# Four-layer transformer on one core: norm, routing and attention without fences between them, first projections beside the ranks, statistics, adds and the final store in other stages

## Chip, core and metric

The kernel runs on one core of a Trainium2 chip. The metric is device microseconds of one execution, and lower is better. The engines are named as in the profile: PE is the matmul engine (PEld its weight loads), DVE the vector engine, ACT the scalar engine, POOL the GpSimd engine, and SP issues most transfers. Each engine runs its own instruction stream in order and waits on semaphores.

## What is computed

Four layers run over x, 2048 tokens of 128 values in fp32 (8 sequences of 256). Each layer adds an attention branch and a feed-forward branch of the same normalized rows:

```python
xn = _layernorm(x, axis=-1)
x = x + _L0_attn_ref(xn, ...) + _L0_ffn_ref(xn, ...)
xn = _layernorm(x, axis=-1)
x = x + _L1_attn_ref(xn, ...) + _L1_ffn_ref(xn, ...)
xn = _layernorm(x, axis=-1)
x = x + _L2_attn_ref(xn, ...) + _L2_ffn_ref(xn, ...)
xn = _layernorm(x, axis=-1)
x = x + _L3_attn_ref(xn, ...) + _L3_ffn_ref(xn, ...)
return x
```

- Attention 0, 1 and 3 are softmax attention with 16 heads of 8 values (1 is causal). Attention 2 has one head of 128 with relative positions; it first applies an RMS norm to xn.
- Feed-forward 0 routes each token to one of 14 experts, 1 to two of 8 (after an RMS norm of its own, and it adds its own input xn as a skip), 2 lets each of 16 experts choose 32 tokens per sequence, and 3 is an attention with a residual, a second layer norm and one of 8 experts per token.

## The kernel before

x stays in SBUF as 16 tiles of 128 tokens. The program is a list PHASES of 19 phases that every engine walks through: setup, then norm, route, attention and sorted for layers 0 and 1; norm, top, norm (RMS), relative for layer 2; norm, fold, attention, norm (of z), route, sorted for layer 3. Behind every phase stands `fence` (L290 and the line behind it): the engine drains, adds one to phase_end, and waits until all four compute engines have.

- **norm**: DVE takes bn_stats and bn_aggr of 16 tiles (L305, L310), works out 1/sigma (`rs`, by way of one ACT square root), DVE and ACT write the normalized tiles, PE transposes them into four PSUM banks (L417), and DVE and ACT copy two banks each into xT (L366, L393). PE runs matmuls without use (L300) beside the statistics.
- **route m**: PE multiplies each xT tile by the router weights (L1051), DVE picks experts, PE counts ranks with 17 matmuls (L982, L985), and DVE's rank chain (`rank_dve`, L1010 to L1042) turns them into `place`, the row each token goes to. Route 1 (m=1) also makes the RMS scale (L1903 to L1911, with ACT's L1136), adds the skip on POOL (L1149), scales xn on ACT (L1140), and has two chosen experts and an ACT exponential (L1143). Route 2 belongs to layer 3; its DVE ends with x += z (L1094).
- **attention a**: 8 batches of 256 tokens (16 in the last attention). The queries and keys of a batch are projected by PE (L449), taken out of PSUM by DVE with the bias (`project_dve`), and then split into three bf16 parts in Z by `split`: w=0 is the query half, w=1 the key half. For batch 0 POOL splits w=1 and DVE w=0; all later batches are POOL's. Then PE transposes Z (`T`, L594), DVE and ACT copy the transposes, PE makes scores (`S1`, L612), DVE takes maxima, and so on in an order written out by hand. POOL also scatters rows to sorted_in in DRAM between its splits (L1438).
- **sorted m**: SP loads tiles of 128 sorted rows, PE, DVE and ACT run the expert on each, POOL scatters the results to token_out (L1450), SP reads them back in four quarters (L1252), and DVE adds them to x (L1357, L1360, L1363, L1368).
- Behind the last fence SP stores x with one transfer (L1973).

Of the kernel before, what the change touches and what calls it, by code (L numbers as in the profile page):

```python
# [56 lines left out]
def build(nc, packs, x_in, out, sorted_in, token_out, stop=99):  # L57
    with ExitStack() as ctx:
# [46 lines left out]
        stored = sem("stored")  # L105
        cleared = [sem(f"cleared{m}") for m in range(3)]
# [8 lines left out]
        skip_added = sem("skip_added")  # L115
# [16 lines left out]
        pool_done = sem("pool_done")  # L132
        pe_out = sem("pe_out")
# [142 lines left out]
        router1 = sb("router1", [P, L1E])  # L276

# [24 lines left out]
        def norm_dve(dve, own, c, src, dst, rms, eps, affine):  # L302
            g = nc.vector
            for t in range(TILES):
                own.inc(g.bn_stats(stats[:, t, :], src[:, t, :]))  # L305
                if t % 4 == 1:
                    dve.sem_inc(pulse, 1)  # L307
            own.wait(dve)
            for t in range(TILES):
                own.inc(g.bn_aggr(mv[:, t, :], stats[:, t, :]))  # L310
                if t % 8 == 1:
                    dve.sem_inc(pulse, 1)
            own.wait(dve)
            if rms:
                own.inc(g.tensor_tensor(nt[:, :], mv[:, :, 0], mv[:, :, 0], ALU.mult))
                own.wait(dve)
                own.inc(g.tensor_tensor(nt[:, :], nt[:, :], mv[:, :, 1], ALU.add))
# [44 lines left out]
        def copy_T(g, q, affine):  # L362

            dst = xT[:, 512 * q:512 * q + 512]
            if affine is None:
                g.tensor_copy(dst, ring[:, q, :])  # L366
            elif affine[1] is None:
                g.tensor_scalar(dst, ring[:, q, :], affine[0], None, ALU.mult)
            else:
                g.tensor_scalar(dst, ring[:, q, :], affine[0], affine[1], ALU.mult, ALU.add)  # L370

        def norm_act(act, c, src, dst, rms, affine):
# [16 lines left out]
            for q in (0, 2):  # L389
                act.wait_ge(pe_out, c["pe_out"] + q + 1)  # L390
                dst = xT[:, 512 * q:512 * q + 512]
                if affine is None:
                    nc.scalar.activation(dst, ring[:, q, :], ACT.Copy)  # L393
                elif affine[1] is None:
                    nc.scalar.activation(dst, ring[:, q, :], ACT.Identity, scale=affine[0])
                else:
                    nc.scalar.activation(dst, ring[:, q, :], ACT.Identity, scale=affine[0], bias=affine[1])
            c["pe_out"] += 4

        def norm_pe(pe, c, dst):  # L400
            for k in range(6):
# [43 lines left out]
        def project_qk_pe(pe, a, b):  # L445
            A, own_b = layer_of(a, b)
            for t in range(TPB):
                at = (2 * own_b + t) * P
                ins = nc.tensor.matmul(bank7[:, t * SEQ:(t + 1) * SEQ], xT[:, at:at + P], A["w"][:, 0:2 * P],  # L449
                                       start=True, stop=True)  # L450
# [10 lines left out]
        def project_dve(dve, a, b):  # L461
# [328 lines left out]
        def attention_dve(dve, own, a):  # L790
# [95 lines left out]
        def attention_act(act, a):  # L886
# [45 lines left out]

            project_act(act, a, 0, bank6)
            T(0, 0)
# [362 lines left out]
        def sorted_dve(dve, own, c, m):  # L1297
# [54 lines left out]
            if m == 0:  # L1352
                bias_dve(dve, own, c)
# [872 lines left out]
```

## Time and profile before

| | before |
|---|---|
| time, median of 3 runs | 1129.42 us (1129.41 to 1130.93) |
| profiled execution, its own time | 1131.54 us |
| its span | 1129.6 us |
| mean granted PE clock | 0.908 of full speed |
| busy: PE, DVE, ACT, POOL | 919.3, 766.2, 635.7, 382.5 us |

The span is what the trace covers; the time has 1.9 us around it. No engine is busy for the whole span, so the shares are averages over phases with different limits. The granted clock is given as a share of 2.4 GHz; 0.50 is 1.2 GHz. A row of the time order reads: start, busy time, engine, line, operation, output and inputs, count of merged instructions, and in brackets the idle time of the engine ahead of it with what ended it.

### The profile page before, as it was taken

The numbers are of one execution on the slowest core, as the hardware profiler recorded it, in microseconds if no ns is written. First come the engines' busy times: TensorE is split into PE (matmuls) and PEld (weight loads), VectorE is DVE, ScalarE is ACT, GpSimd is POOL, SyncE is SP. The second block draws the span as 40 slices with busy tenths as digits, with TensorE's granted clock in tenths as the row PEclk, the third lists the DMA queues.
The fourth block names the chain that finished last, engine by engine and source line by source line (L and its number), as shares of the span: only waits on it lengthen the run. The fifth ranks groups of instructions, "written<-read, shape, count | busy, mean of one in ns | idle before, by whom it ended". The sixth has DMA issues, their size and how long they took to land. (4 is left out here: it accounts for less than half of the span.)

```text
span 1129.6 us, 27385 instructions
## 1 busy us (share of the span) xinstructions
PE 919.3 (81%) x9844; PEld 667.6 (59%) x9850; DVE 766.2 (68%) x1898; ACT 635.7 (56%) x1076; POOL 382.5 (34%) x571
## 2 busy tenths in 40 slices
PE   3489997966699998964898889769999999984293
PEld 1445654854477777962577577546666556543293
DVE  5589984546688874746736644678998899856152
ACT  2068886743177775642143445438888888872161
POOL 1256540541566631650001000045433443300452
PEclk9589999886599998987999999969999999996597
DMA  9400000323000001336000000000000000000123
GB/s 380 167 13 12 16 4 8 87 80 154 14 14 27 26 8 39 86 88 218 0 1 0 1 0 0 1 1 2 2 2 1 2 2 2 2 1 5 53 66 98
DMA packets 30375, 47.50 MB, mean 42 GB/s; under 512 B 4384, under 2 KB 26400, under 8 KB 29648
## 3 DMA queue, kind: packets, MB, share of 16 engines
q1 hardware_dynamic: 25312, 35.89, 9.6%
q0 software_dynamic: 4960, 10.20, 2.8%
q8 instruction: 69, 1.13, 0.4%
q14 instruction: 34, 0.28, 0.1%
HBM read 34.83 MB, written 17.25 MB: 46 GB/s over the span
## 5 line engine op out<-in xcount | busy, mean ns | idle before, releaser
L912 ACT ACTIVATE work<-ring 128x1024 f32<-128x1024 f32 (+1 forms) x256 | 249.4, 974 | 72.6 <-PE ring L649 50.8
L808 DVE TENSOR_REDUCE mrow<-ring 128x4 f32<-128x1024 f32 x192 | 233.7, 1219 | 32.5 <-PE ring L612 32.5
L1450 POOL DMA_INDIRECT token_out<-work,row_no x91 | 89.0, 978 | 141.4 <-DVE work L1326 80.3
L682 PE MATMUL bank<-work,Vaug 128*32 128x256 f32 (+1 forms) x2048 | 132.2, 371 | 1.6 <-DVE work L829 1.2
L513 POOL CAST Z<-work 128x512 bf16<-128x512 f32 (+1 forms) x122 | 81.4, 667 | 110.8 <-DVE work L479 85.2
L1271 PE MATMUL ring<-work 128*128 128x128 f32 x612 | 92.5, 293 | 2.2 <-DVE work L1316 1.2
L1271 PEld LDWEIGHTS ring<-work 128*128 128x128 f32 x612 | 81.2, 204 | 8.9 <-DVE work L1316 5.9
L594 PE MATMUL ring<-identb,Z 128*128 128x128 bf16 x1024 | 74.1, 231 | 13.5 <-DVE Z L510 13.3
L901 ACT ACTIVATE work<-bank 128x512 bf16<-128x512 bf16 x128 | 76.7, 599 | 11.7 <-PE bank L636 11.7
L682 PEld LDWEIGHTS bank<-work,Vaug 128*32 128x32 f32 x2048 | 63.9, 109 | 31.8 <-issue 3.8
L594 PEld LDWEIGHTS ring<-identb,Z 128*128 128x128 bf16 x1024 | 63.3, 104 | 26.2 <-DVE Z L510 15.1
L300 PE MATMUL bank<-maskb,identb 128*128 128x512 bf16 x127 | 36.2, 440 | 50.2 <-DVEq L307 47.4
L1281 PE MATMUL ring<-work 128*128 128x128 f32 x456 | 66.0, 277 | 0.3 <-ACT work L1399 0.3
L516 POOL MEMSET Z<- 128x64 bf16 x29 | 4.5, 156 | 181.2 <-PE bank L636 181.2
L1281 PEld LDWEIGHTS ring<-work 128*128 128x128 f32 x456 | 58.8, 194 | 0.6 <-issue 0.6
L636 PE MATMUL bank<-identb,Z 128*128 128x128 bf16 x512 | 52.4, 227 | 5.5 <-DVE work L472 2.0
L1265 PE MATMUL bank<-common,work 128*128 128x128 f32 x91 | 26.9, 296 | 36.8 <-DMA work<-sorted_in 36.7
L300 PEld LDWEIGHTS bank<-maskb,identb 128*128 128x128 bf16 x132 | 13.8, 110 | 71.7 <-POOLq L290 46.9
L612 PE MATMUL ring<-qkT 64*128 64x256 bf16 (+1 forms) x512 | 50.8, 283 | 4.6 <-DVE qkT L798 4.3
L649 PE MATMUL ring<-work,qkT 64*128 64x256 bf16 (+1 forms) x512 | 50.5, 277 | 1.4 <-DVE mrow L808 0.9
L1438 POOL DMA_INDIRECT sorted_in<-xn,place x48 | 46.9, 978 | 12.9 <-issue 12.1
L1307 DVE COPY work<-region_b 128x512 f32 x62 | 28.0, 451 | 34.1 <-PE ring L1281 24.3
(331 smaller groups left out, 2057.2 us busy)
## 6 DMA issues: line engine op xcount, KB each, us to landing
work<-sorted_in SPq DMA_DIRECT2D x91, 64.5 KB, 1.9
region_b<-in_pack SPq DMA_DIRECT2D x1, 4747.5 KB, 13.9
region_a<-in_pack SPq DMA_DIRECT2D x1, 4242.0 KB, 12.3
region_a<-in_pack SPq DMA_DIRECT2D x1, 3598.0 KB, 14.2
region_b<-in_pack SPq DMA_DIRECT2D x1, 3332.5 KB, 22.3
xT<-token_out SPq DMA_DIRECT2D x12, 256.0 KB, 4.1
sorted_in<-in_unused_rows SPq DMA_DIRECT2D x1, 2515.5 KB, 34.1
sorted_in<-in_unused_rows SPq DMA_DIRECT2D x1, 1870.5 KB, 27.3
```

What stands on the lines that cost most here:

```text
L513: return g.tensor_copy(dst, src.unsqueeze(2).to_broadcast([P, R, count, HD]))
L594: ins = nc.tensor.transpose(ringb[:, s + p // 2, at:at + P], Zb[b % 2][:, w, t, 8 * h + 2 * p:8 * h + 2 * p + 2, :], identb[:, :])
L612: ins = nc.tensor.matmul(ring[:, s + h, at:at + keys], qkT[b % 2][head_rows(h), p, 0, t * P:(t + 1) * P], qkT[b % 2][head_rows(h), p, 1, 0 ...
L636: ins = nc.tensor.transpose(bank7b[:, at:at + P], Zb[b % 2][:, 0, t, 2 * p:2 * p + 2, :], identb[:, :])
L649: ins = nc.tensor.matmul(ring[:, s + h, t * SEQ:(t + 1) * SEQ - from_q], qkT[b % 2][head_rows(h), p, 1, t * P:(t + 1) * P], q2T[head_rows( ...
L682: ins = nc.tensor.matmul(bank6[32 * j:32 * j + 32, g * SEQ + from_q:(g + 1) * SEQ], Vaug[:, b % 2, t, 32 * head:32 * head + 32], PT[:, PT_ ...
L808: g.tensor_reduce(mrow[:, p, :], ring[:, s:s + 2, :].rearrange("p h (t n) -> p (h t) n", t=2), AX_X, ALU.max).then_inc(red_done, 1)
L901: g.activation(q2T[:, j % 2, :, :], bank7b[:, 0:512].rearrange("p (a n) -> p a n", a=2), ACT.Copy).then_inc(q2_evac, 1)
L912: g.activation(PT[:, PT_SLOT[p], :].rearrange("p (h n) -> p h n", h=2)[:, :, 0:width], ring[:, s:s + 2, 0:width], ACT.Exp, scale=SC).then_ ...
L1271: ins = nc.tensor.matmul(ring[:, slot, fc * P:(fc + 1) * P], B["w"][:, slot, fc * P:(fc + 1) * P], B["rowsT"][:, slot % 2, :], start=True, ...
L1281: ins = nc.tensor.matmul(ring[:, 4 + slot % 2, 0:P], B["h"][:, slot, fc * P:(fc + 1) * P], B["w"][:, slot, at:at + P], start=(fc == 0), st ...
L1450: nc.gpsimd.indirect_dma_start(token_out, bass.IndirectOffsetOnAxis(row_no[:, j:j + 1], 0), TILE[m]["y"][:, j, :], None).then_inc(rows_out ...
```

## The change

- Engines no longer wait at the fence behind a norm that a route follows, and behind a route that an attention or a sorted phase follows; they still drain and count. Route waits for single quarters of xT instead, and its PSUM banks move from 6 and 7 to two of the ring.
- Of the four xT copies DVE takes three (quarters 0, 1, 3), ACT one.
- In attention 0 and 1, ACT instead of DVE takes the projections of batches 0 and 1 out of PSUM (`first_qk_act`), POOL instead of DVE splits the query half of batch 0, and in attention 0 the bias of these two batches is added by a matmul.
- The statistics of norms 1 and 2 are taken in the sorted phase ahead, quarter by quarter behind the adds; the RMS norm uses the statistics of the norm ahead of it.
- In route 1 ACT makes x + xn from x in 16 instructions instead of POOL's one add.
- x += z moves from route 2 to the end of sorted 2. The store goes in four quarters.

```diff
+        def flows_on(n):
+            now, then = (PHASES[k][0] if k < len(PHASES) else None for k in (n, n + 1))
+            return (now, then) in (("norm", "route"), ("route", "attention"), ("route", "sorted"))
...
             eng.drain().then_inc(phase_end, 1)
-            eng.wait_ge(phase_end, 4 * st["fence"])
+            if not flows_on(st["fence"] - 1):
+                eng.wait_ge(phase_end, 4 * st["fence"])
...
+            if stats_of == "here":
...
             if rms:
-                own.inc(g.tensor_tensor(nt[:, :], mv[:, :, 0], mv[:, :, 0], ALU.mult))
+                own.inc(g.tensor_tensor(nt[:, :], rs[:, :], rs[:, :], ALU.mult))
...
-            for q in (1, 3):
+            for q in (0, 1, 3):
                 dve.wait_ge(pe_out, c["pe_out"] + q + 1)
-                copy_T(g, q, affine)
+                copy_T(g, q, affine).then_inc(xT_dve, 1)
...
+        def tail_pe(pe, c):
+            for q in range(4):
                 c["pulse"] += 1
                 pe.wait_ge(pulse, c["pulse"])
-                idle_matmuls(bank7[:, :], 3 if k < 4 else 2)
+                idle_matmuls(bank7[:, :], 4)
...
+                if a == 0 and b < 2:
+                    nc.tensor.matmul(here, xT[:, at:at + P], A["w"][:, 0:2 * P], start=True, stop=False)
+                    ins = nc.tensor.matmul(here, ones[0:1, 0:P], A["bias"][0:1, :], start=False, stop=True)
...
+        def first_qk_act(act, a, b):
+
+            act.wait_ge(proj_done, 8 * a + b + 1)
+            nc.scalar.activation(qkf[:, b, :].rearrange("p (w s c) -> p w s c", w=2, s=2),
+                                 bank7[:, :].rearrange("p (s w c) -> p w s c", w=2, s=2), ACT.Copy).then_inc(qk_evac, 1)
...
+            if a < 2:
+                split(nc.gpsimd, pool, own, 0, 0, z_first, res[:, 0, :])
...
-            project_dve(dve, a, 0)
-            project_dve(dve, a, 1)
-            split(g, dve, own, 0, 0, z_first, PT[:, 4, 0:512])
+            if a == 2:
+                project_dve(dve, a, 0)
+                project_dve(dve, a, 1)
+                split(g, dve, own, 0, 0, z_first, PT[:, 4, 0:512])
...
+            norms = (1, 2, 6)[m]
             for t in range(TILES):
-                ins = nc.tensor.matmul(bank7[:, t * E:(t + 1) * E], xT[:, t * P:(t + 1) * P], weights, start=True,
+                if t == 0:
+                    pe.wait_ge(xT_dve, 3 * norms - 2)
...
             if m == 1:
+                g.tensor_scalar(skip[:, 0, :], rs[:, :], 1.0, None, ALU.add)
+                g.tensor_copy(skip[:, 1, :], ve[:, :]).then_inc(skip_ready, 1)
...
-                step(g.tensor_tensor(x[:, :, :], x[:, :, :], z[:, :, :], ALU.add))
...
+                act.wait_ge(skip_ready, 1)
+                for t in range(TILES):
+                    nc.scalar.activation(x[:, t, :], x[:, t, :], ACT.Identity, scale=skip[:, 0, t:t + 1],
+                                         bias=skip[:, 1, t:t + 1])
                 act.wait_ge(rms_ready, 1)
-                act.wait_ge(skip_added, 1)
...
-                nc.gpsimd.tensor_tensor(x[:, :, :], x[:, :, :], xn[:, :, :], ALU.add).then_inc(skip_added, 1)
...
+            if m == 2:
+                own.inc(g.tensor_tensor(x[:, :, :], x[:, :, :], z[:, :, :], ALU.add))
+                own.wait(dve)
...
+                if m < 2:
+                    own.wait(dve)
+                    for t in range(4 * q, 4 * q + 4):
+                        own.inc(g.bn_stats(stats[:, t, :], x[:, t, :]))
+                    own.wait(dve)
+                    dve.sem_inc(pulse, 1)
+                    for t in range(4 * q, 4 * q + 4):
+                        own.inc(g.bn_aggr(mv[:, t, :], stats[:, t, :]))
...
-            sp.wait_ge(phase_end, 4 * len(PHASES))
-            sp.dma_start(out.rearrange("(t p) c -> p t c", p=P), x[:, :, :]).then_inc(stored, 16)
-            sp.wait_ge(stored, 16)
+            for q in range(4):
+                sp.wait_ge(x_final, q + 1)
```

ACT's queue from the norm of layer 1 to the first copies of attention 1 reads so before; the last row copies the first transposes:

```order
L383 ACTIVATE xn<-x,ve,rs 128x128 x8
L393 ACTIVATE xT<-ring 128x512 x2
L1136 ACTIVATE sd<-ve 128x16
L1140 ACTIVATE xn<-xn,rs 128x128 x16
L1143 ACT_TABLE_LOAD
L1143 ACTIVATE mx<-mx 128x16
L495 ACTIVATE Vaug<-bank 128x32x8
L894 ACTIVATE qkT<-ring 128x1024 x2
```

With the change the same stretch of ACT reads:

```order
L393 ACTIVATE xn<-x,ve,rs 128x128 x8
L402 ACTIVATE xT<-ring 128x512
L1180 ACTIVATE sd<-ve 128x16
L1183 ACTIVATE x<-x,skip 128x128 x16
L1187 ACTIVATE xn<-xn,rs 128x128 x16
L1190 ACT_TABLE_LOAD
L1190 ACTIVATE mx<-mx 128x16
L505 ACTIVATE work<-bank 128x512
L522 ACTIVATE Vaug<-bank 128x32x8
L505 ACTIVATE work<-bank 128x512
L924 ACTIVATE qkT<-ring 128x1024 x2
```

Sixteen instructions on x stand ahead of the scalings of xn, and the two evacuations of projections (work<-bank) stand behind the exponential (mx<-mx).

POOL's queue with the change, at the start of attention 0, from the middle of the key half's split of batch 0 on (Z0 holds batch 0, Z1 batch 1):

```order
L557 TENSOR_TENSOR work<-work,Z0 128x256
L540 CAST Z0<-work 128x32x2x8
L561 TENSOR_TENSOR work<-work,Z0 128x256
L537 CAST Z0<-work 128x32x8
L543 MEMSET Z0 128x32x2
L540 CAST Z0<-work 128x32x24
L546 TENSOR_TENSOR work<-work,Z0 128x256
L540 CAST Z0<-work 128x32x16
L550 TENSOR_TENSOR work<-work,Z0 128x256
L537 CAST Z0<-work 128x32x8
L543 MEMSET Z1 128x32x2
L540 CAST Z1<-work 128x32x24
```

The six rows from the first memset (L543) on are the query half of batch 0, which was DVE's; the splits of batch 1, from the second memset on, began in their place before.

DVE at the end of sorted 0, before:

```order
L1178 TENSOR_TENSOR x<-x,ring 128x512 x4
L1360 SCALAR_TENSOR_TENSOR x<-xT,mx,x 128x128 x16
L305 BN_STATS stats<-x 128x6 x16
L310 BN_AGGR mv<-stats 128x2 x16
L321 TENSOR_SCALAR ve<-mv 128x16
```

And with the change:

```order
L1221 TENSOR_TENSOR x<-x,ring 128x512 x4
L1407 SCALAR_TENSOR_TENSOR x<-xT,mx,x 128x128 x4
L1420 BN_STATS stats<-x 128x6 x4
L1424 BN_AGGR mv<-stats 128x2 x4
L1407 SCALAR_TENSOR_TENSOR x<-xT,mx,x 128x128 x4
L1420 BN_STATS stats<-x 128x6 x4
L1424 BN_AGGR mv<-stats 128x2 x4
```

The same 48 instructions stand in four groups of twelve.

## Rows read from the trace of the kernel before

**Rows 1.** Time order, PE from route 0 to the first transposes of attention 0.

```profile
27.39 4.87 PE L1051 MATMUL bank<-region_a,xT 128*128 128x14 f32 x32 [0.82 <-DVEq L290]
...
44.54 2.08 PE L449 MATMUL bank<-region_a,xT 128*128 128x256 f32 x4 [7.32 <-DVEq L290]
...
54.12 3.35 PE L594 MATMUL ring<-identb,Z 128*128 128x128 bf16 x32 [4.54 <-DVE Z L510]
```

**Rows 2.** Time order, DVE and POOL splitting at once, attention 0.

```profile
47.61 0.61 POOL L513 CAST Z<-work 128x512 bf16<-128x512 f32 x1 [31.70 <-DVE work L479]
...
50.26 0.88 DVE L513 CAST Z<-work 128x768 bf16<-128x768 f32 x1
...
51.43 0.93 POOL L513 CAST Z<-work 128x768 bf16<-128x768 f32 x1
51.71 0.93 DVE L513 CAST Z<-work 128x512 bf16<-128x512 f32 x1
...
53.48 0.58 DVE L510 CAST Z<-work 128x256 bf16<-128x256 f32 x1
...
55.06 0.61 POOL L513 CAST Z<-work 128x512 bf16<-128x512 f32 x1
```

**Rows 3.** Time order, norm and route of layer 1 up to attention 1.

```profile
260.19 3.19 ACT L383 ACTIVATE xn<-x,ve,rs 128x128 f32<-128x128 f32 x8 [1.57 <-DVE ve L340]
...
264.72 4.15 POOL L1149 TENSOR_TENSOR x<-x,xn 128x2048 f32<-128x2048 f32 x1 [22.92 <-DVEq L290]
264.80 4.10 DVE L1080 TENSOR_SCALAR router<-region_b 128x8 f32<-128x8 f32 x1 [0.20 <-DVEq L290]
...
269.04 6.97 PE L1051 MATMUL bank<-router,xT 128*128 128x8 f32 x32 [5.17 <-POOLq L290]
...
269.51 0.22 ACT L1136 ACTIVATE sd<-ve 128x16 f32<-128x16 f32 x1 [5.17 <-DVE ve L1905]
...
270.94 4.78 ACT L1140 ACTIVATE xn<-xn,rs 128x128 f32<-128x128 f32 x16 [1.22 <-DVEq L1084]
...
280.35 0.22 ACT L1143 ACTIVATE mx<-mx 128x16 f32<-128x16 f32 x1 [3.33 <-DVE mx L1112]
...
297.15 3.60 PE L594 MATMUL ring<-identb,Z 128*128 128x128 bf16 x32 [4.54 <-DVE Z L510]
...
309.51 1.12 PE L594 MATMUL ring<-identb,Z 128*128 128x128 bf16 x16
```

**Rows 4.** Time order, DVE at the ends of sorted 0 and sorted 1.

```profile
249.35 4.29 DVE L1360 SCALAR_TENSOR_TENSOR x<-xT,mx,x 128x128 f32<-128x128 f32 x16
...
258.20 0.17 DVE L321 TENSOR_SCALAR ve<-mv 128x16 f32<-128x16 f32 x1
...
511.12 1.14 DVE L1363 SCALAR_TENSOR_TENSOR x<-xT,mx,x 128x128 f32<-128x128 f32 x4 [0.99 <-DMA xn<-token_out]
```

**Rows 5.** Time order, DVE in the RMS norm.

```profile
626.71 3.19 DVE L305 BATCH_NORM_STATS2 stats<-xn 128x6 f32<-128x128 f32 x16
...
631.14 0.18 DVE L315 TENSOR_TENSOR nt<-mv 128x16 f32<-128x16 f32 x1
```

**Rows 6.** Time order, the end of route 2, and DVE's wait for gathered rows.

```profile
1037.04 0.17 DVE L1033 CAST place<-mx 128x16 int32<-128x16 f32 x1
...
1038.63 2.28 DVE L1094 TENSOR_TENSOR x<-x,z 128x2048 f32<-128x2048 f32 x1
...
1041.79 1.02 POOL L1438 DMA_INDIRECT sorted_in<-work,place  x1 [0.55 <-POOL work L1430]
...
1118.85 0.69 DVE L1357 TENSOR_TENSOR x<-x,xT 128x512 f32<-128x512 f32 x1 [6.23 <-DMA xT<-token_out]
```

**Rows 7.** The final store's issue; a gather of one quarter by issue and landing.

```profile
1122.91 0.38 SPq L1973 DMA_DIRECT2D out<-x  x1
...
xT<-token_out SPq DMA_DIRECT2D x12, 256.0 KB, 4.1
```

**Rows 8.** Busy time by stretch: PE, PEld, DVE, ACT, POOL, granted clock, DMA.

```profile
74.00:90.00 16.00, 15.63 (x203) 9.80 (x198) 13.85 (x24) 13.23 (x18) 10.07 (x17) 1.00 0.05 15
```

More of the change, by code:

```diff
@@ L276, in build @@
         router1 = sb("router1", [P, L1E])
+        skip = sb("skip", [P, 2, TILES])
         lg = sb("lg", [P, TILES, 16])
@@ L300, in idle_matmuls, with norm_dve @@
                 nc.tensor.matmul(bank, identb[:, :], maskb[:, :, :].rearrange("p t n -> p (t n)"), start=True, stop=True)
-        def norm_dve(dve, own, c, src, dst, rms, eps, affine):
+        def norm_dve(dve, own, c, src, dst, rms, eps, affine, stats_of):
             g = nc.vector
[L304 to L313, printed above, removed]
+            if stats_of == "here":
+                for t in range(TILES):
+                    own.inc(g.bn_stats(stats[:, t, :], src[:, t, :]))
+                    if t % 4 == 1:
+                        dve.sem_inc(pulse, 1)
+                own.wait(dve)
+                for t in range(TILES):
+                    own.inc(g.bn_aggr(mv[:, t, :], stats[:, t, :]))
+                    if t % 8 == 1:
+                        dve.sem_inc(pulse, 1)
+                own.wait(dve)
             if rms:
-                own.inc(g.tensor_tensor(nt[:, :], mv[:, :, 0], mv[:, :, 0], ALU.mult))
+                own.inc(g.tensor_tensor(nt[:, :], rs[:, :], rs[:, :], ALU.mult))
                 own.wait(dve)
-                own.inc(g.tensor_tensor(nt[:, :], nt[:, :], mv[:, :, 1], ALU.add))
+                own.inc(g.tensor_tensor(nt[:, :], nt[:, :], mv[:, :, 1], ALU.mult))
                 own.wait(dve)
@@ L365, in copy_T @@
             if affine is None:
[L366 to L370, printed above, removed]
+                return g.tensor_copy(dst, ring[:, q, :])
+            if affine[1] is None:
+                return g.tensor_scalar(dst, ring[:, q, :], affine[0], None, ALU.mult)
+            return g.tensor_scalar(dst, ring[:, q, :], affine[0], affine[1], ALU.mult, ALU.add)
         def norm_act(act, c, src, dst, rms, affine):
@@ L388, in norm_act, with norm_pe @@
             c["act_out"] += 5
[L389 to L397, printed above, removed]
+            act.wait_ge(pe_out, c["pe_out"] + 3)
+            dst = xT[:, 512 * 2:512 * 3]
+            if affine is None:
+                ins = nc.scalar.activation(dst, ring[:, 2, :], ACT.Copy)
+            elif affine[1] is None:
+                ins = nc.scalar.activation(dst, ring[:, 2, :], ACT.Identity, scale=affine[0])
+            else:
+                ins = nc.scalar.activation(dst, ring[:, 2, :], ACT.Identity, scale=affine[0], bias=affine[1])
+            ins.then_inc(xT_act, 1)
             c["pe_out"] += 4
-        def norm_pe(pe, c, dst):
-            for k in range(6):
+        def tail_pe(pe, c):
+            for q in range(4):
                 c["pulse"] += 1
                 pe.wait_ge(pulse, c["pulse"])
-                idle_matmuls(bank7[:, :], 3 if k < 4 else 2)
+                idle_matmuls(bank7[:, :], 4)
+        def norm_pe(pe, c, dst, stats_of):
+            if stats_of == "here":
+                for k in range(6):
+                    c["pulse"] += 1
+                    pe.wait_ge(pulse, c["pulse"])
+                    idle_matmuls(bank7[:, :], 3 if k < 4 else 2)
             pe.wait_ge(dve_out, c["dve_out"] + 1)
@@ L1049, in route_pe @@
                 pe.wait_ge(router_scaled, 1)
+            norms = (1, 2, 6)[m]
             for t in range(TILES):
[L1051 removed]
+                if t == 0:
+                    pe.wait_ge(xT_dve, 3 * norms - 2)
+                if t == 4:
+                    pe.wait_ge(xT_dve, 3 * norms - 1)
+                if t == 8:
+                    pe.wait_ge(xT_act, norms)
+                if t == 12:
+                    pe.wait_ge(xT_dve, 3 * norms)
+                ins = nc.tensor.matmul(ring[:, 4, t * E:(t + 1) * E], xT[:, t * P:(t + 1) * P], weights, start=True,
                                        stop=True)
@@ L1938, in build @@
             ("setup",),
-            ("norm", x, xn, False, 1e-5, None), ("route", 0), ("attention", 0), ("sorted", 0),
-            ("norm", x, xn, False, 1e-5, None), ("route", 1), ("attention", 1), ("sorted", 1),
-            ("norm", x, xn, False, 1e-5, None), ("top",),
-            ("norm", xn, y, True, 1e-6, (col(region_a, PACK2, "g"), None)), ("relative",),
-            ("norm", x, xn, False, 1e-5, None), ("fold",), ("attention", 2),
-            ("norm", z, y, False, 1e-5, (w3("ln2w"), w3("ln2b"))), ("route", 2), ("sorted", 2),
+            ("norm", x, xn, False, 1e-5, None, "here"), ("route", 0), ("attention", 0), ("sorted", 0),
+            ("norm", x, xn, False, 1e-5, None, "tail"), ("route", 1), ("attention", 1), ("sorted", 1),
+            ("norm", x, xn, False, 1e-5, None, "tail"), ("top",),
+            ("norm", xn, y, True, 1e-6, (col(region_a, PACK2, "g"), None), "last"), ("relative",),
+            ("norm", x, xn, False, 1e-5, None, "here"), ("fold",), ("attention", 2),
+            ("norm", z, y, False, 1e-5, (w3("ln2w"), w3("ln2b")), "here"), ("route", 2), ("sorted", 2),
         ][:stop]
```

50 lines of the change are left out of this document (33 added, 17 removed).

## The prediction

> **What bounds the kernel now.** I read the profile's page first: no engine is busy throughout, so what counts is the joints between phases. The time order of each joint then shows which wait ends last.
>
> After route 0, PE stood 7.32 us at the fence and another 4.54 us until DVE had split batch 0 [rows 1]; its rank matmuls were done at 44.54 - 7.32 = 37.22, its first transposes began at 54.12. Everything between is DVE's rank chain, one projection and DVE's split, one behind the other. Layer 1 has the same joint, longer: transposes at 297.15, after POOL's add of the skip had held DVE, and through DVE the router matmuls and ACT [rows 3]. In route 2 the scatter started 4.58 us after `place` was written (1037.21 to 1041.79), behind x += z and a fence [rows 6]. At the end one store takes 1129.6 - 1122.91 = 6.7 us with nothing beside it [rows 7]. The attention batches themselves run with PE busy 15.63 of 16 us at a granted clock of 1.00, the 2.4 GHz level [rows 8]; the change leaves them alone.
>
> **Route 0 to attention 0.** PE's router matmuls waited 0.82 us for the other engines' drains behind its own transposes [rows 1]. Quarters 0 and 1 are in xT before the last transposes end, so about 0.7 is gained (0 to 0.82). Their 4.87 us stay. PE then flows from its ranks at 36.5 into batch 0: projection 2.08, and the bias as two more matmuls of 256 columns, which I price like the two there, 2.08 [rows 1]: done at 40.7. Before, the projection ended at 46.62 and POOL started 0.99 later [rows 1, 2]; with ACT as carrier I take the same: POOL at 41.7. POOL does two splits in a row; w=1 of batch 0 and w=0 of batch 1, which is the same work, took 47.61 to 55.06, 7.45 us [rows 2]. Transposes start at 49.2 instead of 54.12: **4.9 us gained**. Its cover: DVE's chain ended ahead of 44.54 and moves up 0.7, so at 41.7 it has some 2.1 us left (six instructions, L1033 to L1042); even at 0.76 each in turn with POOL (next part) it is free at 47. If the bias is hidden 5.9, if POOL takes a third longer 2.4.
>
> **Route 1 to attention 1.** POOL's 4.15 us instruction held a DVE instruction on 8 columns for 4.10 us [rows 3]. Without it DVE does that one and two on `skip` at about 0.2 each, like the 0.18 of a row of that size [rows 5], so the square root moves from 269.51 by 3.5 us to 266.0, plus 0.4 from the tail below: 266.4. Behind it on ACT's queue wait 16 skip instructions at 3.19 / 8 = 0.40, that is 6.4, then the 16 scalings, 4.78, a table load of 1.3 (270.94 + 4.78 to 280.35 - 3.33) and the exponential, 0.22 [rows 3]: over at 279.3 instead of 280.57. DVE is ready for it sooner: router matmuls from 265.9, 4.9 to 7.0 us long, and 4.3 us of choosing behind them (276.01 to 280.35) give 275.1 to 277.2. So **ACT is the new bound of route 1** and gives the rank chain only 1.3 us. But the projection (2.1 us on PE) is ready by then, so ACT's evacuation follows the exponential, POOL starts at about 280.3, and the two splits end at 287.8; transposes 9.3 us earlier than 297.15.
>
> Now the cover. From the exponential on, DVE's rank chain runs while POOL splits. When both split, DVE's five instructions took 50.26 to 54.06, 0.76 each: one got through per POOL instruction, and DVE's cast from 51.71 ended 0.28 after POOL's cast from 51.43 [rows 2]. So they take turns. 22 DVE instructions remain, 17 of the kinds seen held (casts, copies, tensor_scalar, adds of two SBUF operands); three copies and adds are issued in pairs without a wait, which I count as half: 15.5 turns, 11.8 us, DVE free at 292.0 instead of before the transposes. The first scores need DVE's copy of the transposes (0.7) and PE's second half of them: before, PE ended these at 300.75 [rows 3]; now the copy is last, 292.7. **8.0 us gained**. Both ends: no turns, 9.3; all 22 take a turn, 16.7 us, 297.7 with the copy, 3.1, or 1.9 with the dearest tail.
>
> The Trainium skill (SBUF — State Buffer, Who interferes with whom) has the pair of ports that DVE and GpSimd share as an exclusive lock: whoever starts first keeps it for its instruction; copies, casts, tensor_scalar and instructions with two SBUF inputs want it, reductions do not. By it the count is 17 turns: 12.9 us, and 7 us gained in place of 8. It speaks against putting POOL beside the ranks, and the two rows above agree with it.
>
> Batch 1's splits now end 7.45 us behind the first transposes; its own transposes came 12.4 us behind them (309.51 against 297.15 [rows 3]), so that delay costs nothing, and 4.9 us must be lost before it does.
>
> **Tails and norms.** In sorted 0 nothing waited between the adds from 249.35 and 258.20 [rows 4]; the statistics only change place, and there are eight more waits of DVE on its own last result. The nearest row is a whole drain of DVE, 0.20 [rows 3]; I take a quarter of it, since nothing else has to empty: **0.4 lost** (0 to 1.6), counted above. In sorted 1 the statistics fill a wait of 0.99 for gathered rows [rows 4] and pay the same: **0.6 gained** (-0.6 to 1.0). The RMS norm loses 626.71 to 631.14 [rows 5]: **4.4 gained** (4.2 to 4.5), because DVE is alone on that path. The copy of quarter 0 that DVE takes from ACT lies ahead of the last transposes, which both wait for: nothing, and 0.7 if those came earlier. The sparser idle matmuls of norms 1 and 2 lie on PE while it has nothing else; the rest is a rival below.
>
> **Route 2 and the end.** Router matmuls 0.7 earlier, as in layer 0. The row numbers are written during the norm, and the scatter follows `place` after 0.1 instead of 4.58: **5.2 gained**, as SP's loads and all of sorted 2 hang on the 16th scatter. x += z, 2.28 us, moves under a DVE wait of 6.23 [rows 6]: nothing, or up to 2.3 lost if it holds POOL's last two scatters to token_out. The last quarter is stored alone: SP is idle by then, and a gather of the same 256 KB landed in 4.1 [rows 7]; with 0.4 for the end, 6.7 becomes 4.5: **2.2 gained** (0 if four stores land no sooner than one, 4 if the rest is all overlap).
>
> **Sum.** 4.9 + 8.0 + 0.6 + 4.4 + 5.2 + 2.2 = 25.3 us. The profiled execution took 1131.54 (span 1129.6 and 1.9 around it), 0.2% over the median; the terms are differences inside it, so I take them off the median: 1129.4 - 25.3 = 1104.1. All low ends give 2.4 + 1.9 - 0.6 + 4.2 + 2.9 + 0 = 10.8, so 1118.6; all high ends 5.9 + 9.3 + 1.0 + 4.5 + 5.2 + 4 = 29.9, so 1099.5.
>
> **Rivals.** *The lock is the new fence.* Every remaining rank instruction takes a turn, and in attention 0 POOL's splits stretch by a third: 8.0 becomes 3.1 and 4.9 becomes 2.4, time 1111.5. For it: 4.10 us of waiting for an instruction on 8 columns. Against it: the 7.45 us of POOL's two splits already hold five turns of DVE [rows 2].
> *The end was hidden anyway.* The add holds the scatters and the quarters land together: 2.3 + 2.2 less, 1108.6. For it: by their order the add falls together with the last two scatters. Against it: in the rows DVE waits for POOL, and no row shows the reverse for a scatter.
> *ACT and the lock matter less.* No turns, store overlapped: 1.3 + 1.8 more, 1101.
> *Slower: the PE clock.* The warm-up ahead of norms 1 and 2 becomes bursts beside the adds, and attention would run on at 1.2 GHz. A batch whose rows take twice as long costs up to 15.6 us more [rows 8], so 1.6 such batches eat the sum; two give 1135, all eight of an attention 1229. Against it: before, attention 0 began after PE had waited 7.32 us [rows 1], and its batches held 2.4 GHz all the same [rows 8].
> *The change doesn't do what it says* would be engines that still meet at every joint, by their own waits: only the RMS norm, store and add remain, 4.4 + 2.2 + 2.3, time 1120.5. ACT in route 1 is such a wait, but its price is counted.
>
> **Chances.** Forecast 0.60 (1101.5 to 1107), lock 0.15, end hidden 0.12, better 0.07, still meeting 0.03, slower 0.03. The range 1099 to 1112 takes in the first four up to their own values. 0.2%, 2.3 us, is about what a measurement tells from no change: faster 0.96, same 0.01, slower 0.03.
>
> **What would show it.** Router matmuls of layer 0 right behind PE's transposes; first transposes of attention 0 near 49 and of attention 1 near 287; in route 1 an ACT without gaps from the square root to the exponential, and DVE rank instructions of 0.15 to 0.3 us that now last 0.6 to 0.9; the first `max` reductions of attention 1 later than their scores allow because DVE comes late; route 2's first scatter within 0.3 us of `place`; four stores, the last under 5 us. The prediction is wrong if POOL's two splits take 9 us or more, if DVE is free before POOL, or if the granted clock in an attention's middle is below 0.9.

## The result, and the profile after

| | before | changed kernel |
|---|---|---|
| six executions beside each other | 1130.27 us median (1129.41 to 1133.50) | 1111.60, 1112.85, 1114.66, 1116.30, 1136.06, 1139.70 us |
| run `again`: eleven before, six changed | 1130.90 us median | 1112.23, and five from 1137.62 to 1140.65 us |
| ratio, the four lower executions to before | | 0.9852 (0.9834 to 0.9871): 1113.5 us |
| profiled execution, span | 1131.54, 1129.6 us | 1136.06, 1134.3 us |

The forecast was 1104.1 (1099 to 1112). The ratio leaves out the executions above 1136, and the profiled one, which is among them, ran one loop at half the PE clock; with all six the median is 1115.48, and 1139.79 in the second six. So there are two results to explain: executions near 1113 are 17 us faster instead of 25, and 7 of 12 are slower than before.

**The two joints.** Time order of PE and POOL, route 0 to attention 0, changed kernel (compare [rows 1, 2]):

```profile
26.51 3.74 PE L1094 MATMUL ring<-region_a,xT 128*128 128x14 f32 x32
...
35.24 1.21 PE L468 MATMUL bank<-region_a,xT 128*128 128x256 f32 x2
...
47.87 3.39 PE L623 MATMUL ring<-identb,Z 128*128 128x128 bf16 x32 [2.52 <-POOL Z L537]
```

```profile
40.73 0.61 POOL L540 CAST Z<-work 128x512 bf16<-128x512 f32 x1 [24.99 <-ACT work L505]
...
47.41 0.40 POOL L537 CAST Z<-work 128x256 bf16<-128x256 f32 x1
```

The router matmuls begin without a wait, the projection stands right behind the ranks, and POOL's two splits take 40.73 to 47.81, 7.1 us. The transposes start 6.25 earlier than at 54.12. In layer 1 (compare [rows 3]) ACT goes from the square root to the exponential without a gap:

```profile
263.05 0.22 ACT L1180 ACTIVATE sd<-ve 128x16 f32<-128x16 f32 x1 [1.85 <-DVE ve L1961]
263.17 6.25 ACT L1183 ACTIVATE x<-x,skip 128x128 f32<-128x128 f32 x16
269.32 4.77 ACT L1187 ACTIVATE xn<-xn,rs 128x128 f32<-128x128 f32 x16
274.10 1.28 ACT L1190 ACT_TABLE_LOAD   x1
275.40 0.21 ACT L1190 ACTIVATE mx<-mx 128x16 f32<-128x16 f32 x1
```

**The tails** (compare [rows 4]). DVE and PE where sorted 0 and sorted 1 end:

```profile
253.61 0.38 DVE L1424 BATCH_NORM_AGGREGATE mv<-stats 128x2 f32<-128x6 f32 x4
255.53 0.17 DVE L332 TENSOR_SCALAR ve<-mv 128x16 f32<-128x16 f32 x1 [1.53 <-PEq L299]
...
508.99 0.38 DVE L1424 BATCH_NORM_AGGREGATE mv<-stats 128x2 f32<-128x6 f32 x4
510.90 0.18 DVE L332 TENSOR_SCALAR ve<-mv 128x16 f32<-128x16 f32 x1 [1.54 <-PEq L299]
```

```profile
253.58 1.89 PE L310 MATMUL bank<-maskb,identb 128*128 128x512 bf16 x4 [0.57 <-DVEq L1422]
...
508.95 1.89 PE L310 MATMUL bank<-maskb,identb 128*128 128x512 bf16 x4 [1.74 <-DVEq L1422]
```

DVE waits 1.53 and 1.54 us at the fence behind the sorted phase, which the change keeps, until PE has done the last four idle matmuls: these start with DVE's last aggregation and take 1.89 us at a granted clock of 0.50. Before, DVE went on at once. The waits of DVE on its own results cost too: from the first add to the end of the last aggregation of sorted 0 it needs 10.28 us instead of 8.82, and of sorted 1 14.65 instead of 14.59, although the wait of 0.99 for gathered rows is gone there.

**The loop of `top`.** It makes products of 512 columns and of one column (L1744 and L1749; before L1688 and L1693). Stretches before (columns as in [rows 8]), then in the changed kernel:

```profile
544.00:548.00 4.00, 1.83 (x6) 0.90 (x6) 3.08 (x5) 0.44 (x1) 0.00 (x0) 1.00 0.01 2
548.00:552.00 4.00, 4.00 (x27) 3.04 (x25) 3.71 (x7) 1.01 (x3) 0.54 (x1) 1.00 0.00 0
```

```profile
534.00:535.00 1.00, 0.23 (x1) 0.27 (x2) 0.86 (x3) 0.00 (x0) 0.00 (x0) 1.00 0.00 0
535.00:536.00 1.00, 1.00 (x3) 0.43 (x3) 1.00 (x2) 0.00 (x0) 0.00 (x0) 0.79 0.00 0
536.00:540.00 4.00, 4.00 (x16) 2.97 (x14) 2.60 (x5) 0.60 (x1) 0.00 (x0) 0.50 0.00 0
...
584.00:588.00 4.00, 4.00 (x16) 3.05 (x14) 0.00 (x0) 0.60 (x1) 0.00 (x0) 0.50 0.00 0
588.00:592.00 4.00, 3.65 (x11) 2.77 (x11) 0.00 (x0) 1.12 (x3) 0.00 (x0) 0.50 0.00 0
592.00:596.00 4.00, 4.00 (x17) 3.36 (x16) 0.96 (x2) 2.37 (x6) 0.00 (x0) 0.80 0.00 0
```

The loop's first products, before and in the changed kernel:

```profile
546.17 1.96 PE L1688 MATMUL ring<-work,xg 128*128 128x512 f32 x4 [2.37 <-issue]
```

```profile
534.77 2.94 PE L1744 MATMUL ring<-work,xg 128*128 128x512 f32 x4 [2.37 <-issue]
```

PE entered the loop at 1.00 after an idle stretch of 2.37 us in both. Before, the clock stayed at 1.00. In the changed kernel it fell to 0.50 about 1 us into the loop and stayed there with PE busy 4.00 of 4 us until the next stage. The loop lasted 589.05 - 534.77 = 54.3 us instead of 574.68 - 546.17 = 28.5: **25.8 us lost**, which is about the distance between the two groups of times.

**Route 2 and the end** (compare [rows 6, 7]), by engine:

```profile
1048.35 0.17 DVE L1067 CAST place<-mx 128x16 int32<-128x16 f32 x1
...
1120.21 2.28 DVE L1398 TENSOR_TENSOR x<-x,z 128x2048 f32<-128x2048 f32 x1
1127.74 1.47 DVE L1403 TENSOR_TENSOR x<-x,xT 128x512 f32<-128x512 f32 x2 [5.25 <-DMA xT<-token_out]
1129.87 1.48 DVE L1403 TENSOR_TENSOR x<-x,xT 128x512 f32<-128x512 f32 x2 [0.66 <-DMA xT<-token_out]
```

```profile
1049.40 1.02 POOL L1494 DMA_INDIRECT sorted_in<-work,place  x1 [21.84 <-DVEq L1068]
...
1120.05 0.96 POOL L1506 DMA_INDIRECT token_out<-work,row_no  x1 [0.30 <-issue]
1121.32 2.01 POOL L1506 DMA_INDIRECT token_out<-work,row_no  x1 [0.30 <-issue]
```

```profile
1128.46 3.29 SPq L2030 DMA_DIRECT2D out<-x  x4
```

The scatter follows `place` after 0.88 us. POOL's last scatter takes 2.01 us beside x += z, 0.96 otherwise. From DVE's last add to the end there are 1134.3 - 1131.35 = 2.95 us, where 6.74 lay before, behind this row:

```profile
1121.38 1.48 DVE L1357 TENSOR_TENSOR x<-x,xT 128x512 f32<-128x512 f32 x2 [0.97 <-DMA xT<-token_out]
```

How far the changed kernel leads, from the starts of the same instructions in both traces:

| place | lead, us |
|---|---|
| transposes of attention 0 | 6.25 |
| first adds of sorted 0 | 5.64 |
| `ve` of norm 1 | 2.67 |
| transposes of attention 1 | 13.11 |
| first adds of sorted 1 | 13.09 |
| `ve` of norm 2 | 11.53 |
| loop of `top`, start | 11.40 |
| end of that loop | -14.37 |
| `relative`, behind the RMS norm | -10.19 |
| transposes of the last attention | -11.72 |
| router matmuls of route 2 | -11.16 |
| scatter of route 2 | -7.61 |
| DVE's adds in sorted 2 | -8.89 |
| end of the span | -4.70 |

### The profile page after: what moved, and what is told of

Read it like the earlier page. It is cut to its first block and busy times, and to the rows that moved or that the text cites. A ratio compares the mean times of both kernels' runs of the same rounds, so it can differ in the third digit from the quotient of the medians.

```text
span 1134.3 us, 27337 instructions
## 1 busy us (share of the span) xinstructions
PE 950.1 (84%) x9836; PEld 684.0 (60%) x9842; DVE 758.1 (67%) x1858; ACT 641.3 (57%) x1090; POOL 386.2 (34%) x582
## 3 DMA queue, kind: packets, MB, share of 16 engines
q8 instruction: 69, 1.13, 0.4%
## 5 line engine op out<-in xcount | busy, mean ns | idle before, releaser
L540 POOL CAST Z<-work 128x512 bf16<-128x512 f32 (+1 forms) x126 | 84.0, 667 | 124.0 <-ACT work L505 65.6
L310 PE MATMUL bank<-maskb,identb 128*128 128x512 bf16 x111 | 39.3, 507 | 48.0 <-DVEq L1422 25.1
L543 POOL MEMSET Z<- 128x64 bf16 x31 | 5.1, 166 | 176.6 <-PE bank L665 176.6
```

The costliest lines, as they stand in the source:

```text
L310: nc.tensor.matmul(bank, identb[:, :], maskb[:, :, :].rearrange("p t n -> p (t n)"), start=True, stop=True)
L540: return g.tensor_copy(dst, src.unsqueeze(2).to_broadcast([P, R, count, HD]))
```

## Experiments

All are the changed kernel with the edit shown; each ratio is to runs of the kernel before on the same chip. There were three chips (`again`, `here`, `warm`, `early`; then `warm_last`, `mended`, `mended_more`, `fences_back`; then the other four), on which the kernel before had medians of 1130.90, 1131.66 and 1130.74: a difference of 1 us between versions of different chips is not a result.

**again**: the changed kernel, unedited.

> The changed kernel once more, unedited. In its profiled execution the loop of `top` (L1744, L1749) ran with PE busy 4.00 of 4 us at a granted clock of 0.50 for 54 us, against 28 us at 1.00 before. Theory 1 (PE's clock, and it varies from one execution to the next): where the loop is granted 1.00 the time is 1110 to 1116, where it is granted 0.50 it is 1135 to 1140, and nothing lies between. Theory 2 (the loop is granted 0.50 in every execution and something else sets the spread): each profile shows 0.50 there, also one whose time is near 1112.

Measured: 1112.23 once, five from 1137.62 to 1140.65, nothing between. The profiled one (1140.16) has the loop at 54.3 us. No execution near 1112 was profiled, but the mean granted clock is on record for all twelve: 0.907 to 0.913 in the five near 1113, 0.884 to 0.890 in the seven others. With a loop of 28.5 us at 1.00, the 0.887 of the first profile would become 0.909. That speaks for theory 1; the next runs decide.

**here**: the statistics of norms 1 and 2 back in the norms.

```diff
-            ("norm", x, xn, False, 1e-5, None, "tail"), ("route", 1), ("attention", 1), ("sorted", 1),
-            ("norm", x, xn, False, 1e-5, None, "tail"), ("top",),
+            ("norm", x, xn, False, 1e-5, None, "here"), ("route", 1), ("attention", 1), ("sorted", 1),
+            ("norm", x, xn, False, 1e-5, None, "here"), ("top",),
...
-                if m < 2:
-                    own.wait(dve)
-                    for t in range(4 * q, 4 * q + 4):
-                        own.inc(g.bn_stats(stats[:, t, :], x[:, t, :]))
...
-                    if phase[1] < 2:
-                        tail_pe(pe, c)
```

> Statistics of norms 1 and 2 back in the norms, as before the change; all else as changed. Theory 1 (the move of the statistics is what costs): DVE's waits of 1.53 and 1.54 us for PE at the two fences go, the four bursts of idle matmuls go with them, and the loop of `top` is granted 1.00 as before: 1104 to 1108 in every execution. Theory 2 (the move is harmless, the clock of `top` falls because the phases ahead became shorter): times as the changed kernel's, 1110 to 1116, and a loop at 0.50 in some executions.

Measured: 1107.81 (1106.61 to 1108.80), ratio 0.9791 (0.9774 to 0.9808), none higher. From the first adds to `ve` 8.87 and 13.98 us pass, against 11.82 and 16.18 in the changed kernel and 8.85 and 14.62 before. The move of the statistics is a loss in both places. PE's clock at the loop's start (530.51) in this version:

```profile
528.00:530.00 2.00, 0.14 (x2) 0.00 (x0) 0.88 (x2) 0.60 (x1) 0.00 (x0) 1.00 0.00 0
530.00:532.00 2.00, 1.49 (x2) 0.84 (x3) 1.86 (x4) 0.00 (x0) 0.00 (x0) 0.52 0.00 0
532.00:534.00 2.00, 2.00 (x6) 0.89 (x4) 1.86 (x4) 0.00 (x0) 0.00 (x0) 0.62 0.00 0
534.00:536.00 2.00, 2.00 (x16) 1.77 (x16) 0.71 (x2) 0.77 (x2) 0.30 (x1) 1.00 0.00 0
```

It fell here too, against theory 1, but already in the idle stretch ahead of the loop, and rose again in the loop's first products. The same 2.37 us without work cost 1.5 us (a loop of 30.0) instead of 25.8. In the three profiles with a loop of 54 us (changed kernel, `again`, `early`) the fall came about 0.8 to 1.3 us inside the loop. So it seems to matter whether the fall comes ahead of the loop or just inside. Four profiles can't prove that, nor can four executions prove that this version always runs near 1108.

**warm** and **warm_last**: idle matmuls (work without use for PE) fill both idle stretches of `top`, or only the second, right ahead of the loop. The first line changed below belongs to `warm` alone.

```diff
-            idle_matmuls(ring[:, 5, :], 4)
+            idle_matmuls(ring[:, 5, :], 16)
...
             ins.then_inc(pe_out, 1)
+            idle_matmuls(ring[:, 5, :], 12)
```

> Twelve idle matmuls more behind the router matmuls of `top` and twelve behind its last transposes, at 0.21 us each about 2.6 us in each of the two stretches in which PE was idle 2.9 and 2.4 us; all else as changed. Theory 1 (what PE does right ahead of the loop decides its clock): the loop is granted 1.00 in every execution, 1108 to 1116 without any near 1136. Theory 2 (the clock is lost earlier, by the bursts beside the adds): some executions still near 1136; and with 0.43 us for each idle matmul at 1.2 GHz the transposes then come up to 2.5 us later.

Measured: 1109.84 (1109.77 to 1110.78), ratio 0.9811 (0.9795 to 0.9827), none higher; the loop takes 28.5 us.

> Of warm's two additions only the second: twelve idle matmuls behind the last transposes of `top`, none in the first idle stretch. Theory 1 (the idle stretch just ahead of the loop decides): the loop at 1.00 in every execution, 1109 to 1116. Theory 2 (the clock is already lost by the first idle stretch of 2.92 us, after which it stood at 0.67 and came back only for a while): the loop at 0.50 in some executions, times near 1136.

Measured: 1112.19 (1110.92 to 1112.36), ratio 0.9829 (0.9808 to 0.9849), none higher. In its profile the first idle stretch does cost the clock, and `top`'s other idle matmuls win it back ahead of the loop:

```profile
526.00:528.00 2.00, 1.26 (x4) 0.44 (x5) 1.56 (x6) 0.04 (x1) 0.00 (x0) 0.60 0.00 0
528.00:530.00 2.00, 2.00 (x7) 0.78 (x6) 1.70 (x6) 0.00 (x0) 0.00 (x0) 0.55 0.00 0
530.00:532.00 2.00, 2.00 (x11) 0.94 (x10) 1.72 (x5) 0.00 (x0) 0.00 (x0) 1.00 0.00 0
```

So theory 1 holds: in the changed kernel the 2.37 us without work right ahead of the loop decide. Of the 40 executions of the seven versions that follow `early` below, all with these matmuls, none is above 1114 but the ten with the fences, and in each of their profiles the loop takes 28.5 us. Why the kernel before keeps its clock over the same 2.37 us is not shown.

**early**: the last burst in each tail left out.

```diff
-                idle_matmuls(bank7[:, :], 4)
+                if q < 3:
+                    idle_matmuls(bank7[:, :], 4)
```

> The fourth burst of idle matmuls beside the adds of sorted 0 and of sorted 1 is left out, so that PE reaches the fence ahead of DVE; all else as changed. Theory 1 (PE's own warm-up holds DVE at the two fences): ve is written 1.5 us sooner in each of the two norms, 3 us less where the clock of `top` is the same: 1107 to 1113. Theory 2 (DVE would wait there for something else, or the clock makes up for it): same as the changed kernel within 0.2%. The four matmuls fewer may make a loop of `top` at 0.50 more frequent.

Measured: 1108.20 once and five from 1132.06 to 1134.16 (loop at 53.9 us in the profile). From the first adds to `ve` 10.44 and 14.79 us pass, 1.4 less in each, and no wait above 0.2 us is left at the fence. Beside `again` on the same chip the one low time is 4.0 lower and the median of the high ones 6.4, more than the 3 us forecast. DVE's wait was PE's own warm-up. Against `here` 1.6 and 0.8 us remain, so the statistics lose in the tails even without that wait.

**mended**: the edits of `warm` and `early`, and x += z in eight pieces.

```diff
-                own.inc(g.tensor_tensor(x[:, :, :], x[:, :, :], z[:, :, :], ALU.add))
+                for q in range(8):
+                    own.inc(g.tensor_tensor(x[:, 2 * q:2 * q + 2, :], x[:, 2 * q:2 * q + 2, :], z[:, 2 * q:2 * q + 2, :],
+                                            ALU.add))
```

> The idle matmuls of run warm, the burst left out in run early, and x += z in eight instructions of two tiles instead of one. Theory (three separate costs, each at its place): from warm's 1109.8 the two fences give 3.0 back, and POOL's last scatter to token_out, which took 2.01 us while the one add of 2.28 us ran and 0.96 without it, falls to 1.3 or less, which gives 0.7 to 1.1: 1105.7 to 1106.2. Rival: DVE's waits at the fences come back as a later rise of PE's clock in norm 2, or eight adds hold the scatter as long as one: 1108 to 1110.

Measured: 1107.20 (1106.66 to 1108.78), ratio 0.9788 (0.9771 to 0.9805). DVE's pieces and POOL's last scatter:

```profile
1091.93 2.76 DVE L1400 TENSOR_TENSOR x<-x,z 128x256 f32<-128x256 f32 x8
```

```profile
1091.77 0.96 POOL L1509 DMA_INDIRECT token_out<-work,row_no  x1 [0.30 <-issue]
1093.04 1.15 POOL L1509 DMA_INDIRECT token_out<-work,row_no  x1 [0.30 <-issue]
```

All three costs go where they were expected: 1.39 and 1.40 us at the fences, and 1.6 between the first matmul of sorted 2 and DVE's adds. The time falls by 2.6 instead of 3.6 to 4.1. In the two profiles something is given back at two places: 4.59 us lie behind the last add where warm's has 2.86, and from the end of `top`'s loop to `relative` 58.04 us pass instead of 56.70, as PE's granted clock is 0.57 in the first 3 us behind the loop, where it keeps 1.00 in `warm`. What sets either is not shown.

**fences_back**: `warm`, with every fence a meeting of the engines again.

```diff
-            if not flows_on(st["fence"] - 1):
-                eng.wait_ge(phase_end, 4 * st["fence"])
+            if True:
+                eng.wait_ge(phase_end, 4 * st["fence"])
```

> As warm, with every fence a meeting of all four engines again. Theory (the gain in layers 0, 1 and 3 comes from flowing on): with both splits on POOL behind the fence the transposes of attention 0 start at 56 to 57 instead of 48.7, those of attention 1 about 8 later, the scatter of route 2 some 2 after its `place`: 17 to 20 us over warm's 1109.8, so 1127 to 1130. Rival (the engines meet by their own waits anyway): under 1113.

Measured: 1130.62 (1129.09 to 1132.60), ratio 0.9992 (0.9981 to 1.0004): no faster than before, 20.8 us over warm. PE in route 0, and DVE's rank chain of route 1 by its first and last rows:

```profile
45.71 1.22 PE L468 MATMUL bank<-region_a,xT 128*128 128x256 f32 x2 [7.31 <-DVEq L299]
...
58.37 1.89 PE L623 MATMUL ring<-identb,Z 128*128 128x128 bf16 x16 [2.54 <-POOL Z L537]
```

```profile
288.15 0.17 DVE L1044 TENSOR_SCALAR sort<-ring 128x8 f32<-128x8 f32 x1
288.35 0.29 DVE L1047 TENSOR_TENSOR work<-sort,common 128x128 f32<-128x128 f32 x1
...
293.82 0.18 DVE L1076 CAST tile_col<-sort 128x39 int32<-128x39 f32 x1
```

The joints are where the gain is. Behind a fence the changed order is even slower than the old one: from the first projection to POOL's first split, with the bias matmuls and ACT's copy between them, 5.5 us pass instead of 3.1, and POOL's two splits take 7.1 instead of the 6.45 that two engines needed. DVE's chain, alone on DVE, takes 5.85 us. In the changed kernel it ran beside POOL:

```profile
276.35 0.17 DVE L1044 TENSOR_SCALAR sort<-ring 128x8 f32<-128x8 f32 x1
276.55 0.72 DVE L1047 TENSOR_TENSOR work<-sort,common 128x128 f32<-128x128 f32 x1
...
285.13 0.53 DVE L1076 CAST tile_col<-sort 128x39 int32<-128x39 f32 x1
286.04 0.69 DVE L827 COPY qkT<-ring 128x1024 bf16<-128x1024 bf16 x1 [0.38 <-PE ring L623]
```

9.3 us, so 3.5 us for sharing with POOL, and DVE still waits 0.38 us for the transposes.

**mended_more, mended_dve, mended_skip**: `mended` with both edits below, with the first alone (DVE splits the query half of batch 0 in attention 0), and with the second alone (ACT's skip instructions spread over its waits, in place of the one loop).

```diff
-            if a < 2:
+            if a == 1:
                 split(nc.gpsimd, pool, own, 0, 0, z_first, res[:, 0, :])
...
+            if a == 0:
+                dve.wait_ge(qk_evac, 1)
+                split(g, dve, own, 0, 0, z_first, PT[:, 4, 0:512])
```

```diff
+                add_skip(0, 3)
                 act.wait_ge(rms_ready, 1)
...
+                add_skip(3, 6)
...
                 nc.scalar.activation(mx[:, 2, :], mx[:, 2, :], ACT.Exp).then_inc(act_out, 1)
+                add_skip(6, 11)
...
+            if a == 1:
+                add_skip(11, 16)
```

> As mended, and two things more. In attention 0 DVE, not POOL, splits the query half of batch 0: DVE was free at 41.7 and POOL's two splits lasted from 40.7 to 47.8 in the changed kernel; if the two take turns at 0.76 us, DVE's five take 4 to 4.5 us and the transposes start 1.5 earlier. In route 1 ACT's sixteen skip instructions are spread over its waits (3 ahead of the scalings, 3 ahead of the exponential, 5 behind it, 5 between the evacuations): if ACT is the bound there, the exponential starts 3.5 us earlier and the transposes of attention 1 1.6 us earlier, as PE's projection then ends last. Together 3 us under mended: about 1103. Rival: the ports shared by DVE and POOL eat both, and the time is within 0.2% of mended.

> As mended, with DVE instead of POOL splitting the query half of batch 0 in attention 0 (one half of mended_more's addition). In mended_more's profile the transposes of attention 0 stood at 45.32, right behind PE's last bias matmul, against 49.02 in mended, and the adds of sorted 0 at 241.71 against 245.34. Theory (that gain is real and lasts): 3.5 under mended, 1103 to 1104.5. Rival (what comes earlier in attention 0 is given back by PE's clock further on, as mended_more's median of 1108.7 beside mended's 1107.2 would have it): within 0.2% of mended.

> As mended, with only ACT's skip instructions spread over its waits (the other half). In mended_more's profile the router matmuls of layer 1 took 6.8 us instead of 3.9 (PE at 1.2 GHz), so that ACT waited 1.96 us for DVE ahead of the exponential. Theory (ACT is the bound only while PE's router matmuls are fast): with them at 3.9 the transposes of attention 1 come 1.6 earlier, with them at 6.8 no earlier: 1105.5 to 1107.5. Rival (the spread costs something of its own): over 1108.5.

Measured: 1108.67 (1104.94 to 1109.44), 1107.31 (1104.64 to 1110.64) and 1108.43 (1105.59 to 1113.93); mended has 1107.20. None is a clear gain: their ratios, 0.9799, 0.9798 and 0.9809, lie above mended's 0.9788. In mended_dve's profile the transposes of attention 0 stand at 46.25 against 49.02, and the adds of sorted 0 at 241.91 against 245.34, so the 3.4 us are real there. By the scatter of route 2 they are gone: 1.5 go between `relative` and the transposes of the last attention, and 1.8 in the router matmuls of route 2, which take 6.15 us instead of 4.39, as PE's clock falls to 0.50 near their start (in `mended` near their end):

```profile
1007.68 6.15 PE L1098 MATMUL ring<-region_b,xT 128*128 128x8 f32 x32 [0.26 <-issue]
```

```profile
1008.00:1010.00 2.00, 2.00 (x14) 2.00 (x14) 0.27 (x1) 0.00 (x0) 0.00 (x0) 0.64 0.04 8
1010.00:1012.00 2.00, 2.00 (x11) 2.00 (x11) 0.00 (x0) 0.00 (x0) 0.00 (x0) 0.50 0.00 0
```

In mended_skip the router matmuls of layer 1 took 5.70 us, ACT was through with the exponential 2.85 us earlier than in mended, and the transposes came 0.18 earlier: PE's projection had become the last wait, as expected of slow router matmuls. The case with fast ones did not occur, so ACT as a bound is left half tested.

**here_dve**: the statistics back in the norms, the idle matmuls of `warm`, x += z in eight pieces, and DVE's split.

> Statistics back in the norms (run here), the idle matmuls of run warm, x += z in eight pieces, and DVE's split in attention 0. If the savings add up: here's 1107.8, less 0.9 for the end and 3.5 for attention 0, so 1103.4. If the savings of attention 0 are given back: 1106.5 to 1107.

Measured: 1105.24 (1102.80 to 1106.83), ratio 0.9770 (0.9750 to 0.9791), the lowest median of all, 2.3% under before, though its interval overlaps mended's. Of the 4.4 us expected under `here`, 2.6 came.

**one_store**: `mended`, with one transfer at the end.

> As mended, but the rows are stored in one transfer behind the last add, as before the change. Before, 6.74 us lay between DVE's last add and the end; in the changed kernel 2.95, in warm 2.86, in mended 4.59. Theory (the four stores overlap, and the last one alone is short): 2 to 4 us more than mended, so 1109 to 1111. Rival (the store's time is that of one transfer's landing, however much it moves): same as mended within 0.2%.

Measured: 1109.54 (1108.43 to 1110.76), ratio 0.9819 (0.9798 to 0.9840), 2.3 us over mended, on another chip. In its profile 5.46 us lie behind the last add, against 2.8 to 4.9 in the twelve profiles with four stores. So four stores do land sooner than one.

## Why the prediction was wrong, point by point

Two steps failed. The sum has no term for `top`: PE's clock was weighed for the attentions alone, and the loop of `top` lost 25.8 us in 7 of 12 executions. And the idle matmuls of norms 1 and 2 were said to cost nothing beside the adds; they, and the waits priced there, took 4.7 us more than forecast, and this holds for the executions near 1113 too. The points in order:

**Route 0 to attention 0** (4.9 forecast): 6.25 at the transposes, 5.64 at the adds of sorted 0; in the profile of again 5.36 and 3.18. The order and the waits were as forecast, POOL started 1.0 earlier, and PE's clock in the first batches seems to decide how much of it lasts: from 64 to 68 it was 0.93 in the changed kernel's profile and 0.64 in that of `again`.

**Route 1 to attention 1** (8.0): 13.11 - 5.64 = 7.5. That this is near 8.0 is luck. Without tail and lock the forecast would have been 9.7. The tail ahead of it took 3.0 instead of 0.4, ACT's path was 0.7 shorter than forecast, and the lock, priced at 1.3, cost the transposes nothing. It was priced too high: of the 23 instructions of the rank chain (the forecast counts 22) eight were stretched by 0.3 us or more, not 15.5 or the 17 counted by the rule of the Trainium skill (SBUF — State Buffer, Who interferes with whom); its mechanism is seen, 9.3 us against 5.85, but DVE was free before the transposes and the rival of a lock as new fence fell. ACT as the bound of route 1 showed as written.

**Tails** (-0.4 and +0.6): -3.0 and -1.6. The step that failed is that of the sparser idle matmuls, said to lie on PE while it has nothing else. PE had nothing else, but the fence behind the sorted phase makes DVE wait for it: 3.1 us, as `early` shows. The other part is a size: eight waits of DVE on its own result, 0.4 by a quarter of a drain each, cost 1.5 in sorted 0, and in sorted 1 they ate the 0.99 that was to give 0.6. Together 4.7 us less than forecast, the largest miss of the executions near 1113.

**RMS norm** (4.4): from the end of `top`'s loop to `relative` 58.60 us instead of 62.78, 4.2. The norm itself, from the last add of `top` to `relative`, takes 6.49 instead of 10.89: 4.4, as forecast; the other 0.2 lies in `top` behind the loop.

**The last attention** (nothing forecast): 1.5 lost. Its first projection took PE 1.89 us instead of 1.13: the granted clock falls to 0.50 there, behind an idle stretch of 2.18 us, where the kernel before keeps 1.00 behind 2.19. In the profiles of all changed versions the clock falls to 0.50 in this projection or ahead of it, and the way from `relative` to the transposes takes 1.5 us or more longer. It is the pattern of `top`'s loop once more; to fill this stretch was not tried.

**Route 2** (5.2): 0.56 up to the router matmuls and 3.55 from there to the scatter, 4.1. The gap to the scatter became 0.88, not 0.1.

**x += z** (nothing, or up to 2.3 if it holds a scatter): 8.89 - 7.61 = 1.3 lost between the scatter and DVE's adds. The rival that the add holds POOL's scatters was right for the last of them: 2.01 us, and 1.15 with the add in pieces. The Trainium skill (SBUF — State Buffer, Who interferes with whom) has a DVE instruction with two SBUF inputs contend with a GpSimd instruction that reads SBUF; x += z has two such inputs, the scatter reads `row_no`, and the 2.01 agrees. The same section tells of a probe in which a tensor_tensor did not stall a DMA; here one did, and the measurement decides. (The scatter that was running when the add began took its 0.96, and the add its 2.28.)

**Store** (2.2): 2.3 between `mended` and `one_store`; 3.8 behind the last add in this profile (6.74 to 2.95), but 1.8 to 2.3 in the seven profiles with 4.5 to 4.9 us there. From the first of the last adds on it is 8.89 - 4.70 = 4.2.

With 0.1 lost between norm 2 and the loop these give 5.6 + 7.5 - 1.6 - 0.1 + 4.2 - 1.5 + 4.1 - 1.3 + 4.2 = 21.1, and with the loop's 25.8 a loss of 4.7, by which the spans differ. Without the loop, 21.1 off the median is 1108.3, off the profiled time 1110.4; the executions near 1113 (1111.6 to 1116.3) lie up to 8 above. The lead in the profile of `again` is 2.5 smaller at the adds of sorted 0 and stays so, which is a part; none of these executions was profiled, so the rest is open.

**The slower rival** named PE's clock, with a chance of 0.03, and the wrong place. It was argued away by attention 0, which rises to 1.00 again by itself. `top` was not weighed, and once its clock had fallen inside the loop it did not rise by itself in 52 us. A time slower than before came true in 7 of 12 executions. That the sparser warm-up is the reason, as the rival has it, is not shown: in `here`, with the warm-up back in the norms, the clock fell at the same idle stretch, only earlier. (Of 37 runs of before beside the experiments two, not profiled, lay near 1160, at a mean clock of 0.888 and 0.889; whether that is the same loop is open.)

## What to carry to other kernels

A stage that holds a high PE clock may still fail to win it back once it has fallen: look in the trace at the idle time just ahead of each long PE stage, and fill it where the clock matters. Work that only keeps an engine warm counts at every fence that the engine still has to reach. When a change touches what lies ahead of such a stage, one time is not a result: ask for several executions, and for their clocks.

## What the hardware showed that was not expected

PE at 1.2 GHz stayed there through 52 us of busy time (536 to 588) in a loop that ran wholly at 2.4 GHz in the kernel before and in all profiles with the idle matmuls ahead of it; behind it, with products of 256 columns, the clock came back (0.80 from 592 to 596). Four stores in a row ended 2.8 to 3.0 us behind the last add in five profiles and 4.5 to 4.9 in seven, with nothing between; what chooses is not shown.
